# TensorE's output matmuls split in two halves around the aggregation of a graph-attention kernel

## What was changed

`output` takes the pairs that it is to make. TensorE's slot calls it twice: for pairs 0 to 2 behind the transposes of the rows (and `turn_a2`), ahead of the sums, and for pairs 3 to 5 where the whole output stood. The waits are at the head of the first half, the signal `out_mm` at the end of the second; each half has a `nop` of its own. VectorE's and all other engines' programs stay as they are.

```diff
-            def output(i, k):
+            def output(i, k, pairs):
                 t, g = tile(i, k), group(i, k // TILES)
                 j = k % TILES
                 at_h, at_g = t.ring(HT_RING) * P, j * P
-                wait(pe, o_done, t.count(back=1) * 2)
-                pe.wait_ge(gT_done, window(i, g.off * WINS + min(j, WINS - 1)).count() * 2)
+                if pairs[0] == 0:
+                    wait(pe, o_done, t.count(back=1) * 2)
+                    pe.wait_ge(gT_done, window(i, g.off * WINS + min(j, WINS - 1)).count() * 2)
                 pe.nop(nofuse=True)
-                for p in range(PAIRS):
+                for p in pairs:
...
-                last.then_inc(out_mm, 1)
+                if pairs[-1] == PAIRS - 1:
+                    last.then_inc(out_mm, 1)
 
             def slots(i, ks):
                 for k in ks:
@@ -1025,6 +1027,8 @@
                         transposes(i, k)
                     if j == 0 and last.exists():
                         turn_a2(last)
+                    if tile(i, k - OUT_LAG).exists():
+                        output(i, k - OUT_LAG, range(PAIRS // 2))
                     if there(agg):
                         aggregate(agg)
                     if there(window_at(i, k)):
@@ -1032,7 +1036,7 @@
                     if j == 0 and last.exists():
                         sum_scores(i, last)
                     if tile(i, k - OUT_LAG).exists():
-                        output(i, k - OUT_LAG)
+                        output(i, k - OUT_LAG, range(PAIRS // 2, PAIRS))
                     if j == 1 and last.exists():
                         turn_alpha(last)
```

## The program it belongs to

```python
def reference(x, src, dst, W, attn_l, attn_r, W_res):
    h = jnp.maximum(_layernorm(x, axis=-1), 0.0)
    hv = h.reshape(n, H, DIN)
    ft = jnp.einsum('nhd,od->nho', hv, W)
    a1, a2 = jnp.sum(ft * attn_l, axis=-1), jnp.sum(ft * attn_r, axis=-1)
    e = leaky_relu(a1[src] + a2[dst], negative_slope=0.2)
    w = jnp.exp(e - segment_max(e, dst)[dst])
    alpha = w / jnp.maximum(segment_sum(w, dst)[dst], 1e-16)
    agg = segment_sum(alpha[:, :, None] * ft[src], dst)
    res = jnp.einsum('nhd,od->nho', hv, W_res)
    return x + relu((agg + res).reshape(n, H * DOUT))
```

## Baseline

| | before |
|---|---|
| median of 3 runs | 2379.68 us (2376.25 to 2383.33) |
| profiled execution, its own time | 2368.52 us |
| its span | 2366.7 us |
| TensorE matmul busy | 2093.6 us (88%) |
| VectorE busy | 1651.5 us (70%) |
| GpSimd busy | 1438.7 us (61%) |
| ScalarE busy | 1286.0 us (54%) |
| chain that ended last: TensorE / issue / ScalarE / VectorE | 76% / 10% / 6% / 4% |

### One profiled run, no edit

One profiled execution on the slowest core, in us unless ns is written; L12 is line 12 of the kernel. 1 busy time (PEld: TensorE's weight loads), 2 busy tenths in 40 slices (PEclk: granted clock), 3 DMA queues, 4 the chain that ended last, 5 costly groups with the idle time before them and its releaser, 6 DMA issues.

```text
span 2366.7 us, 132517 instructions
## 1 busy us (share of the span) xinstructions
PE 2093.6 (88%) x55180; PEld 1899.7 (80%) x55180; DVE 1651.5 (70%) x4662; ACT 1286.0 (54%) x2688; POOL 1438.7 (61%) x1440
## 2 busy tenths in 40 slices
PE   2889998998998998999998998998988989999887
PEld 1688888888887887888887888887888878888887
DVE  6667776776776676776776776776776776767663
ACT  0555555555555555565555555555555555555553
POOL 4656665665665666666666665665666666666652
PEclk7899999999999999999999999999999999999999
DMA  3456665565655555565565565665665565555552
GB/s 116 127 176 191 194 192 168 187 196 169 192 179 179 181 182 181 182 195 179 181 194 179 184 193 175 189 192 174 194 190 175 190 192 179 179 178 185 179 173 99
DMA packets 159693, 422.48 MB, mean 179 GB/s; under 512 B 27700, under 2 KB 38569, under 8 KB 159036
## 3 DMA queue, kind: packets, MB, share of 16 engines
q1 hardware_dynamic: 133564, 335.17, 42.1%
q0 software_dynamic: 25472, 78.11, 12.9%
HBM read 303.95 MB, written 155.81 MB: 194 GB/s over the span
## 4 chain that ended last, share of the span: by engine, by line
PE 76%; issue 10%; ACT 6%; DVE 4%; POOL 2%; DMA 0%; POOLq 0%; ACTq 0%; DVEq 0%
PE gp L999 22%; PE tp L941 19%; PE op L1013 12%; PE op L1017 10%; PE soft_bank L961 6%; PE soft_bank L978 5%; ACT heT L546 2%; ACT hT L538 2%; DVE own L767 1%; DVE s L769 1%; PE soft_bank L988 1%; ACT gT L554 1%; PE soft_bank L968 1%; POOL g_in L468 1%; PE soft_bank L982 1%
## 5 line engine op out<-in xcount | busy, mean ns | idle before, releaser
L737 DVE SCALAR_TENSOR_TENSOR x_in<-op,x_in 128x384 f32<-128x384 f32 x790 | 401.9, 550 | 437.5 <-PE op L1017 431.0
L461 POOL TENSOR_SCALAR hn<-x_in,rstd,shift 128x768 f32<-128x768 f32 x395 | 386.7, 979 | 434.4 <-DVE shift L730 393.7
L1013 PE MATMUL op<-wres_bd,hT 64*64 64x64 f32 x18960 | 628.9, 223 | 17.0 <-issue 13.5
L1017 PE MATMUL op<-w_bd,gT 64*64 64x64 f32 x18960 | 610.5, 219 | 13.5 <-issue 12.3
L538 ACT ACTIVATE hT<-tp 128x384 f32<-128x384 f32 x790 | 346.0, 488 | 484.3 <-PE tp L941 482.1
L1013 PEld LDWEIGHTS op<-wres_bd,hT 64*64 64x64 f32 x18960 | 524.9, 134 | 84.9 <-issue 73.7
L999 PE MATMUL gp<-onehot,g_in 128*128 128x160 f32 x3792 | 586.5, 305 | 6.3 <-issue 5.5
L468 POOL TENSOR_TENSOR g_in<-g_in,alpha 128x768 f32<-128x768 f32 x316 | 463.9, 1469 | 165.8 <-DVE alpha L779 165.8
L999 PEld LDWEIGHTS gp<-onehot,g_in 128*128 128x128 f32 x3792 | 540.9, 194 | 9.5 <-issue 8.5
L1017 PEld LDWEIGHTS op<-w_bd,gT 64*64 64x64 f32 x18960 | 525.5, 135 | 20.9 <-issue 18.7
L554 ACT COPY gT<-gp 128x480 f32<-128x480 f32 x632 | 322.5, 562 | 380.8 <-PE gp L999 380.8
(11 more groups left out here) (117 smaller groups left out, 1348.0 us busy)
## 6 DMA issues: line engine op xcount, KB each, us to landing
x_in<-in_x SPq DMA_DIRECT2D x395, 384.0 KB, 4.1
out<-x_in SPq DMA_DIRECT2D x395, 384.0 KB, 2.9
locq<-loc_dram SPq DMA_DIRECT2D x79, 160.0 KB, 3.7
segq<-seg_dram SPq DMA_DIRECT2D x79, 129.0 KB
g_in<-in_x,idx POOLq DMA_INDIRECT x316, 4.8
v<-v_dram SPq DMA_DIRECT2D x1, 384.0 KB
seg_dram<-seg SPq DMA_DIRECT2D x2, 129.0 KB, 2.0
loc_dram<-win_near SPq DMA_DIRECT2D x2, 64.0 KB, 1.7
```

Source lines behind the costliest of these rows:

```text
L461: nc.gpsimd.tensor_scalar(hn[:, t.ring(2), :], x_in[:, t.ring(X_RING), :], rstd[:, at, 0:1], shift[:, at, 0:1], ALU.mult, ALU.add).then_in ...
L737: v.scalar_tensor_tensor(rows_of[:, a], op[:, a, 0:HALF].rearrange("p (q d) -> p q d", d=D), 0.0, rows_of[:, a], ALU.max, ALU.add).then_in ...
L1013: mm(op[n, a, D * p:D * p + D], hT[d, p, at_h + D * b:at_h + D * b + D], wres_bd[d, d], start=True, stop=False)
L1017: last = mm(op[n, a, D * p:D * p + D], gT[d, p, at_g + D * b:at_g + D * b + D], w_bd[d, d], start=False, stop=True)
```

## Measured

Slower: a run takes 11.3% more time than it did.

The changed kernel takes 2648.95 us (median of 4 runs, 2648.45 to 2650.67) where the kernel before takes 2378.82 us on the same occasions: a ratio of 1.1135, 95% interval 1.1115 to 1.1154, or about 270 us more.

What follows compares the result with a forecast made beforehand. TensorE, busy 88% of the span, was taken to set the end; waits, gain and switches summed to 1.1 + 0.4 - 0.3 + 0.8 = 2.0 us a group, 158 us over 79 groups, giving 2525 us, range 2455 to 2570.

Steps and rivals of the forecast that it cites:

- the wait for VectorE's additions: TensorE stands ahead of the moved half output: about 1.1 us in the fourth slot, about 0.4 us in the fifth.
- the switch: Second entry into small matmuls beside 128-wide work: estimated 0.2 us a slot, in four slots of five, 0.8 us a group.
- The failed step: Second slot: the 0.4 us for the additions comes out of the softmax sums' wait, about 1.0 us a group.
- The additions hidden behind `project_a2` and `turn_a2`: Fifth to first slot: these two steps on TensorE were to cover VectorE's additions, so no wait was counted.
- The third slot's gain: Second to third slot: the half output covers the wait for ScalarE, 23.5 us in all, so -0.3 us a group.
- the rest of the sum: Terms of the forecast beside the failed step: 1.1 + 0.4 - 0.3 + 0.8 = 2.0 us a group, 158 us over 79 groups.

## Review

### Why the forecast of the direction held and its size did not

The forecast was 2525 us with a range of 2455 to 2570 us; the kernel took 2649 us. The direction held, and so did the wait for VectorE's additions as a cost. One step failed, and it is most of the 124 us that the forecast was short: the second slots took 123.6 us longer, where the forecast had only the switch there, the second entry into the output's 64x64 matmuls: about 15 us (0.2 us, 77 times).

The main cause of the loss is the place of the first half, ahead of the aggregation: there it waits for VectorE's additions, and it delays the aggregation and with it all that ScalarE does behind its copy of the aggregated sums. With the half moved behind the aggregation, still in two halves, the kernel took 2386.27 us, within 0.5% of before.

- **The failed step: in the second slot the new wait of 0.4 us for VectorE's additions costs nothing, as it "is taken from the wait for the softmax sums".** TensorE's `turn_alpha` waits for these sums of VectorE's at the end of that slot. The step holds only if the softmax sums come at a time that the new order doesn't move. They do move: VectorE's scans need ScalarE's exponentials, and ScalarE takes its work in its written order, with the copy of the aggregated sums ahead of the exponentials. Every bit of work put ahead of the aggregation delays the copy, the exponentials, the scans and `turn_alpha` alike. The wait grew from 78.5 to 133.3 us and the second slots from 465.4 to 589.0 us, 1.6 us a group. With the second slot's output alone put back whole the kernel took 2522.45 us (a single run); with only the two exponentials moved ahead of ScalarE's copies it took 2521.76 us. Either gives 126 or 127 us back. 27 us of the 127 are no part of the change's loss: the same move in the kernel before took it from 2377.52 to 2350.73 us. With the exponentials ahead in both kernels the second slots grow by 35 us (418.6 to 453.8 us) instead of 123.6 us, so some 88 us are the delayed exponentials and the rest is the wait for the additions, 0.51 us in the mean, and the switch. The row to have read was VectorE's wait of 0.53 us for the exponentials, in the timeline of the kernel before: it showed ScalarE at the end of that chain.
- **The wait for VectorE's additions held.** For the fourth slot 1.1 us was forecast; TensorE stood 0.90 us there in the mean (median 1.06 us) and the slots grew by 71.9 us. For the fifth 0.4 us was forecast and 0.39 us measured; these slots grew by 19.9 us. In all, the wait for the additions is 156.2 us after. In the changed kernel with the exponentials moved it is even 180.1 us, where the change costs 171 us with the exponentials moved on both sides. That the wait is the cost in the fourth slot is shown by the kernel with the half behind the aggregation: as many switches in that slot, 10.9 us of this wait in all slots together, and 385.1 us in the fourth slots instead of 474.1 us.
- **The additions hidden behind `project_a2` and `turn_a2`, in the first slot: held.** No wait for them shows there; the slots grew by 33.5 us, which is the switch, about 0.3 us a slot at full clock, and more time at half clock (68.7 us in the first slots where it was 40.5 us).
- **The third slot's gain did not come.** The wait for ScalarE's `hT` went from 23.5 to 3.5 us as forecast, but 0.17 us a slot of idle time ahead of the half output and the switch took it back: the 63 of the 77 third slots that ran wholly at full clock took 3.49 us (median), as before (mean 3.59 us, before 3.50). The other 14 ran in part at half clock, 47.8 us in all where it was 1.8 us before, and took 5.05 us in the mean, 20.4 us more in all than 14 of the others; that is most of why it came to +20.5 us in place of about -8 us (-0.3 and +0.2 us, 77 times). The kernel with the half behind the aggregation has the same order of TensorE in the third slot, none of its third slots has a stretch at half clock, and they took 271.7 us where they took 276.3 us before.
- **The cost of the second entry into small matmuls was somewhat low and is the smaller part.** 0.2 us a slot was estimated, for four slots of five; 0.27 to 0.32 us was measured in the first slot, the second half's `nop` included, and the second entry comes in all five slots. The Trainium skill's page "TensorEngine Tiling (Array Packing)", section Key Properties, says that a change of tiling mode drains TensorE; the trace agrees as far as a first slot with one entry more is longer by these 0.27 to 0.32 us.
- **The clock** was 0.966 of full speed after and 0.976 before. At 1.2 GHz, half of full speed, TensorE thus spent about 180 us of 2646.8 us after (twice 0.034) and 114 us of 2366.7 us before. An estimate from these figures: if all of the 66 us more had been matmuls at half speed they would have cost 33 us. Some 46 us of it lie in the third slots, and part of what they lost came back in the fourth: a fourth slot behind one of the 14 took 5.59 us in the mean, the others 6.28 us. How much of the 270 us is the clock's own was not measured by itself.
- **That the rest of the sum came out is partly luck.** The forecast had about 158 us in all, and the four slots other than the second grew by 145.8 us, but with misses that cancel: the third was to gain 8 us and lost 20.5, and the first grew by 33.5 us for a switch of about 15 us, while the fourth grew by 71.9 us where its wait alone was to cost 85 us (1.1 us, 77 times).

ScalarE's behaviour in the failed step has a rule beside it: the Trainium skill's page "PSUM — Partial Sum Buffer", section "Engine vs sequencer instructions", calls the queues of ScalarE, VectorE and GpSimd strict first-in, first-out. The trace of the changed kernel agrees: the exponentials' input `diff` was ready at 1217.73 us, and ScalarE then stood idle until 1218.94 us, when the aggregated sums let its copy of them start; the exponentials ran at 1220.59 us, right behind the two copies that stood ahead of them.

### What to carry to other kernels

Before a wait is booked as absorbing a delay, follow its releaser back over the engines to the point where the chain leaves the engine whose order is changed. If that point lies behind the moved work, the wait moves along and absorbs nothing, and work moved from behind that point to ahead of it lengthens the step by its whole length. Work that only fills time belongs behind the instruction that feeds the longest chain over other engines: the same split cost 270 us ahead of the aggregation and 9 us behind it.

### What the runs showed of the hardware

A stretch with little matmul work was followed by one at half clock (1.2 GHz), and then, after TensorE had been busy for 5.79 of the 6 us from 1206 to 1212, it was back at full clock (2.4 GHz). Windows of the kernel after (us, busy time of TensorE, its weight loads, VectorE, ScalarE and GpSimd, granted clock, DMA share, GB/s):

```profile
1200.00:1202.00 2.00, 0.41 (x13) 0.09 (x4) 0.33 (x1) 0.00 (x0) 1.84 (x2) 1.00 0.71 207
1202.00:1204.00 2.00, 0.76 (x7) 0.77 (x8) 0.99 (x3) 0.19 (x1) 1.71 (x2) 1.00 0.81 285
1204.00:1206.00 2.00, 0.59 (x10) 0.27 (x9) 1.76 (x6) 0.94 (x3) 0.00 (x0) 0.82 0.46 136
1206.00:1208.00 2.00, 1.79 (x43) 1.67 (x43) 0.16 (x1) 0.00 (x0) 1.05 (x1) 0.50 0.05 14
1208.00:1210.00 2.00, 2.00 (x9) 2.00 (x8) 0.00 (x0) 0.00 (x0) 0.00 (x0) 0.50 0.00 0
1210.00:1212.00 2.00, 2.00 (x10) 1.90 (x9) 0.00 (x0) 0.91 (x2) 0.00 (x0) 0.50 0.00 0
1212.00:1214.00 2.00, 2.00 (x72) 1.70 (x73) 0.00 (x0) 0.11 (x1) 0.00 (x0) 0.97 0.00 0
```

TensorE was busy for 1.76 us of the first three windows, 6 us, in the last of which the clock fell. In the half-clock stretch one aggregation took 3.57 us, where at full clock it takes 1.80 to 1.90 us: about twice as long.
